# Experts' matrix products sized by slot counts that are made on the chip, in a layer of eight cores

## The edit

The first block's TensorE adds up this core's own routing masks in 16 matmuls; VectorE clips the count of each expert to the places that are left, and writes four numbers for each expert: the count of slots, at least 16, and for the second, third and fourth group of 128 slots either 512, where the group holds a slot, or 2. In the second block TensorE loads the four numbers of the next expert into registers once per expert and moves them to shape registers, and the matmuls of all experts but the first take their free size from there: the gate-up matmuls stream as many columns as there are slots, and the down matmuls of groups 1 to 3 stream 512 or 2 columns (group 0 always streams 512). Loads, gathers, evictions, the operations of VectorE and ScalarE, and the waits of the second block stay. The program is built with `Bacc` in place of `Bass`.

```diff
@@ -212,6 +213,7 @@
     s_gx = small("s_gx", (128, NO * 8), U32)
     s_w8 = small("s_w8", (128, NO * 8))
     s_cry = small("s_cry", (128, 128))
+    s_cnt = small("s_cnt", (128, 8 * E), U32)
     sc128 = float(ZDIM) ** -0.5
 
 
@@ -550,6 +552,9 @@
                     mm.then_inc(S("dn_pe"), 1)
                 elif what == "FB":
                     count_pe(t, 15)
+                    for k in range(NO):
+                        mm = t.matmul(pb[6][:, 0:E], s_onesb, s_masko[:, k, :], start=(k == 0), stop=(k == NO - 1))
+                    mm.then_inc(S("own_pe"), 1)
                     for k in range(NO):
                         if k == 0:
                             t.wait_ge(S("sg_act"), 1)
@@ -769,6 +774,24 @@
                     v.tensor_copy(s_ixf, s_ixo).then_inc(chain, 1)
                     n += 1
                     v.wait_ge(S("base_dve"), 1)
+                    v.wait_ge(S("own_pe"), 1)
+                    v.wait_ge(chain, n)
+                    v.tensor_scalar(s_sc[0], s_bse, -1.0, float(CAP), OP.mult, OP.add).then_inc(chain, 1)
+                    n += 1
+                    v.wait_ge(chain, n)
+                    v.tensor_tensor(s_sc[0], s_sc[0], pb[6][:, 0:E], OP.min).then_inc(chain, 1)
+                    n += 1
+                    v.wait_ge(chain, n)
+                    cnt8 = s_cnt.rearrange("p (e f) -> p e f", f=8)
+                    v.tensor_scalar(cnt8[:, :, 0], s_sc[0], 16.0, None, OP.max).then_inc(chain, 1)
+                    n += 1
+                    for q in range(1, 4):
+                        v.wait_ge(chain, n)
+                        v.tensor_scalar(s_sc[1], s_sc[0], 128.0 * q, 510.0, OP.is_gt, OP.mult).then_inc(chain, 1)
+                        v.wait_ge(chain, n + 1)
+                        v.tensor_scalar(cnt8[:, :, q], s_sc[1], 2.0, None, OP.add).then_inc(chain, 1)
+                        n += 2
+                    v.wait_ge(chain, n)
                     for b in range(2):
                         pos = pb[5 if b == 0 else 0][:, :].rearrange("p (j e) -> p j e", j=8)
                         pf = s_pf.rearrange("p (j e) -> p j e", j=8)
@@ -977,10 +1000,22 @@
                     t.wait_ge(S("gt_sb"), half)
                 t.transpose(pb[4][:, 0:128], s_gtraw.bitcast(F32), c_ident[:, :]).then_inc(S("gt_pe"), 1)
             t.wait_ge(S("gt_sb"), 2)
+            one = t.alloc_register("one")
+            t.reg_mov(one, 1)
+            regs = [t.alloc_register(f"cnt{f}") for f in range(4)]
+            shape = [[t.shape_register(4 * k + f) for f in range(4)] for k in range(3)]
+
+            def counts(ex):
+                t.reg_load(regs, s_cnt[0:1, 8 * ex:8 * ex + 4])
+                rest = [(one, one)] * 3
+                t.move_shape(shape[ex % 3][0:4], [[(one, regs[f])] + rest for f in range(4)])
+
             for sb in range(4):
                 rows_T(t, sb)
             for r in range(NU + 4):
                 ex, ic = divmod(r, 4)
+                if ic == 0 and ex + 1 < E:
+                    counts(ex + 1)
                 if r < NU:
                     if ic == 0:
                         t.wait_ge(S("et_act"), 4 * (ex + 1))
@@ -989,8 +1024,11 @@
                         t.wait_ge(S("es_dve"), r - 1)
                     for m in range(2):
                         for h in range(8):
-                            mm = t.matmul(GU[r % 2][m][:, :], s_wg[ex % 2][:, h, m * 512 + ic * 128:m * 512 + (ic + 1) * 128],
-                                          s_bufT[ex % 2][:, h, :], start=(h == 0), stop=(h == 7))
+                            out, rows = GU[r % 2][m][:, :], s_bufT[ex % 2][:, h, :]
+                            if ex:
+                                out, rows = (x.shape_from_register(shape[ex % 3][0]) for x in (out, rows))
+                            mm = t.matmul(out, s_wg[ex % 2][:, h, m * 512 + ic * 128:m * 512 + (ic + 1) * 128],
+                                          rows, start=(h == 0), stop=(h == 7))
                         mm.then_inc(S("eg_pe"), 1)
                 if r >= 4:
                     e, q = ex - 1, r - 4
@@ -1001,8 +1039,11 @@
                         if q:
                             t.wait_ge(S("eo_act"), 2 * q - 1 + d)
                         for i in range(4):
-                            mm = t.matmul(EO[d][:, :], s_eact[e % 2][:, i, ic * 128:(ic + 1) * 128],
-                                          s_wd[e % 2][:, i, d * 512:(d + 1) * 512], start=(i == 0), stop=(i == 3))
+                            out, cols = EO[d][:, :], s_wd[e % 2][:, i, d * 512:(d + 1) * 512]
+                            if e and ic:
+                                out, cols = (x.shape_from_register(shape[e % 3][ic]) for x in (out, cols))
+                            mm = t.matmul(out, s_eact[e % 2][:, i, ic * 128:(ic + 1) * 128],
+                                          cols, start=(i == 0), stop=(i == 3))
                         mm.then_inc(S("ed_pe"), 1)
                 if r + 4 < NU:
                     rows_T(t, r + 4)
```

And in the head of `build_program`:

```diff
-    nc = bass.Bass("TRN2", target_bir_lowering=False)
+    nc = Bacc("TRN2", target_bir_lowering=False)
```

More of the change, by code:

```diff
@@ L5 @@
 from concourse.bass import IndirectOffsetOnAxis
+from concourse.bacc import Bacc
 from concourse.bass_utils import run_bass_kernel_spmd
```

## The program it belongs to

```python
def reference(x, ...):                       # x: (8, 2048, 1024), one batch row per core
    xn = _layernorm(x, axis=-1)
    return x + _L0_attn_ref(xn, ...) + _L0_ffn_ref(xn, ...)

def _L0_ffn_ref(hidden_states, gate_w, shared_gate_w, shared_gate_up_w, shared_down_w, expert_gate_up_w, expert_down_w):
    TOP_K = 8
    CAPACITY = 512                           # E = 64 experts, T = 16384 tokens, H = 1024, I = 512
    ...
    w, idx = jax.lax.top_k(probs, TOP_K)
    ...
    e_flat = idx.reshape(-1)
    ...
    onehot = jax.nn.one_hot(e_flat, E, dtype=jnp.int32)
    pos = jnp.take_along_axis(jnp.cumsum(onehot, axis=0) - 1, e_flat[:, None], axis=1)[:, 0]
    slot = jnp.minimum(pos, CAPACITY)
    buf = jnp.zeros((E, CAPACITY + 1, H), x.dtype).at[e_flat, slot].set(x[tok])
    gu_e = jnp.einsum('ech,ehf->ecf', buf, expert_gate_up_w)
    act = _silu(gu_e[..., :I]) * gu_e[..., I:]
    out_e = jnp.einsum('eci,eih->ech', act, expert_down_w)
    y = out_e[e_flat, slot] * w_flat[:, None]
    y = jnp.where((pos < CAPACITY)[:, None], y, jnp.zeros_like(y))
    y = y.reshape(T, TOP_K, H).sum(axis=1)
    return (y + shared).reshape(B, S, H)
```

## Baseline

| | |
|---|---|
| time, median of 3 runs | 5038.15 us (5037.55 to 5049.52) |
| span of the profiled execution, slowest core (1) | 5080.9 us |
| span of core 0 | 5056.1 us |
| spans of cores 2 to 7 | 4798.9 to 4852.7 us |
| core 1, busy: TensorE matmul | 2951.1 us (58%) |
| core 1, busy: VectorE | 2337.9 us (46%) |
| core 1, busy: ScalarE | 1693.6 us (33%) |
| core 1, software DMA queue q0 (GpSimd's) | 331.13 MB, 41.6% of 16 engines' span |

### One profiled run, no edit

One profiled execution on the slowest core, in us unless ns is written; L12 is line 12 of the kernel. 1 busy time (PEld: TensorE's weight loads), 2 busy tenths in 40 slices (PEclk: granted clock), 3 DMA queues, 4 the chain that ended last, 5 costly groups with the idle time before them and its releaser, 6 DMA issues. The chain is left out here.

```text
span 5080.9 us, 47701 instructions; the slowest of 8 cores (4798.9 to 5080.9 us)
## 1 busy us (share of the span) xinstructions
PE 2951.1 (58%) x15040; PEld 1382.3 (27%) x15040; DVE 2337.9 (46%) x3693; ACT 1693.6 (33%) x2134; POOL 823.4 (16%) x768
## 2 busy tenths in 40 slices
PE   1366645946667678868876888344344434444444
PEld 1123312422333233333333333111211211221122
DVE  3412311147667688878887888301400410230033
ACT  2341001025556566656665666201100110110011
POOL 0001442022222122212221221211011001000000
PEclk8578867868888888888988898665566556656655
DMA  8779697279999999999998999433234133212221
GB/s 195 199 158 186 71 46 58 65 152 172 170 175 182 188 188 190 190 188 186 192 189 193 189 187 190 153 95 104 94 93 113 68 93 93 91 58 75 79 67 50
DMA packets 455190, 688.94 MB, mean 136 GB/s; under 512 B 143521, under 2 KB 222241, under 8 KB 454560
## 3 DMA queue, kind: packets, MB, share of 16 engines
q0 software_dynamic: 154080, 331.13, 41.6%
q1 hardware_dynamic: 252736, 266.39, 21.3%
q10 hardware_dynamic: 48128, 88.36, 5.0%
HBM read 833.77 MB, written 164.30 MB: 196 GB/s over the span
## 5 line engine op out<-in xcount | busy, mean ns | idle before, releaser
L992 PE MATMUL pb<-ar 128*128 128x512 bf16 x4096 | 1066.0, 420 | 503.9 <-DMA ar<-egu_w 409.8
L992 PEld LDWEIGHTS pb<-ar 128*128 128x128 bf16 x4096 | 421.2, 106 | 1045.1 <-issue 701.7
L1252 PE MATMUL pb<-ar 128*128 128x512 bf16 x800 | 342.9, 606 | 592.7 <-DMA ar<-mxwT_bf 592.7
L1004 PE MATMUL pb<-ar 128*128 128x512 bf16 x2048 | 490.3, 383 | 20.2 <-DVE ar L925 16.3
L874 POOL DMA_INDIRECT ar<-xn_own_d,ar x256 | 370.4, 1447 | 128.9 <-issue 68.6
L1172 DVE COPY ar<-pb 128x512 f32<-128x512 f32 x32 | 22.1, 692 | 769.9 <-PE pb L1155 769.9
L1031 ACT CAST ar<-pb 128x512 bf16<-128x512 f32 x512 | 287.2, 591 | 192.0 <-PE pb L1004 190.1
L1235 POOL DMA_INDIRECT ar<-out_all,s_gx x128 | 128.3, 1002 | 1343.7 <-PE pb L1155 1310.2
L1320 ACT ACTIVATE ar<-pb,s_mx_b 128x512 f32<-128x512 f32 x96 | 66.0, 687 | 815.0 <-PE pb L1252 710.4
L1078 DVE TENSOR_TENSOR ar<-ar 128x1024 f32<-128x1024 f32 x256 | 313.7, 1226 | 46.0 <-DVE ar L1074 45.9
L1068 DVE TENSOR_TENSOR ar<-ar 128x1024 f32<-128x1024 f32 x256 | 312.3, 1220 | 31.9 <-DMA ar<-BC_d 30.0
(11 more groups left out here) (166 smaller groups left out, 3265.7 us busy)
## 6 DMA issues: line engine op xcount, KB each, us to landing
ar<-egu_w POOLq DMA_DIRECT2D x64, 2048.0 KB
ar<-BC_d SPq DMA_DIRECT2D x128, 512.0 KB, 13.6
ar<-edown_w POOLq DMA_DIRECT2D x64, 1024.0 KB, 18.9
out_all<-ar ACTq DMA_DIRECT2D x256, 256.0 KB, 8.6
ar<-xr POOLq DMA_DIRECT2D x64, 512.0 KB, 13.8
ar<-mxwT_bf SPq DMA_DIRECT2D x100, 256.0 KB, 4.0
ar<-x_own SPq DMA_DIRECT2D x32, 512.0 KB, 11.5
ar<-sgu_w POOLq DMA_DIRECT2D x32, 512.0 KB, 10.2
```

What stands on the lines that cost most here:

```text
L992: mm = t.matmul(GU[r % 2][m][:, :], s_wg[ex % 2][:, h, m * 512 + ic * 128:m * 512 + (ic + 1) * 128], s_bufT[ex % 2][:, h, :], start=(h == ...
L1004: mm = t.matmul(EO[d][:, :], s_eact[e % 2][:, i, ic * 128:(ic + 1) * 128], s_wd[e % 2][:, i, d * 512:(d + 1) * 512], start=(i == 0), stop= ...
L1252: mm = t.matmul(pb[2 + q % 2][:, :], s_mxw[q % 2][:, h, :], s_mxT[:, h, :], start=(h == 0), stop=(h == 7))
```

## A guess before measuring

The prediction took the weight stream on full DMA engines to bound the experts' block of core 1, which with core 0 sets the end. Tail 7 us plus load-free experts 12 us, less 3 us, gave -16 us: 5022 us, range 4950 to 5062.

## Timing with the edit

Change in run time: -4.2%.

The change took 4827.09 us (median of 4 runs, 4805.32 to 4866.14) against 5037.85 us for the kernel before beside it: a ratio of 0.9584, 95% interval 0.9517 to 0.9651. In some executions the cores of one die run at a lower granted clock and take longer; the ratios leave these out, and a profile of such an execution is read on a core of the other die where that matters.

What follows compares the result with a forecast made beforehand.

Steps and rivals of the forecast that it cites:

- the sum: Core 1's path: tail about 7 us, experts waiting for no load 12 us, less 3 us for counts and register loads: about -16 us.
- faster by over 0.3%: Whole kernel: chance 0.50 for this outcome, against 0.35 for within 0.3% and 0.15 for slower.
- the prediction's mechanism: Experts' block: shorter matmuls mostly become longer weight waits; a shorter tail and some experts without load waits save about 16 us.
- about 680 us less of TensorE's work: Experts' block, core 1: about 11 us per expert less matmul time, nearly all turning into longer waits for weights.
- the third group of 128 slots: Down product, core 1: with some 256 slots per expert, groups 2 and 3 (counted from 0) fall away.
- cores 2 to 7 gain more: Whole kernel: these cores gain more than cores 0 and 1 but don't set the end; no size given.
- the 26.5 us per expert: Experts' block, core 1: the scan on VectorE, at about this time, comes next after the weight stream's 32 us per expert.
- The way to the other side: Experts' block: lower TensorE clock plus register loads; 1 us per expert adds 64 us, to about 5100 us; slower had chance 0.15.

## Afterwards

### Why the prediction was wrong

**The main cause.** The kernel got 4% faster because it was built with `Bacc`, which folds semaphore waits into the instructions behind them; instructions that only wait or signal fell from 10062 to 2561 on core 1. With the one line that picks `Bacc` changed and all matmuls left at 512 columns the kernel took 0.9651 and, in a second series, 0.9625 of the time before, where the whole change took 0.9584 and 0.9602. The folding itself was shown too: with waits put onto their operations by hand on four engines, and the old builder, the kernel took 0.9752 of the time before (95% interval 0.9628 to 0.9875). Beside the waits, the new builder left the instructions of every engine on core 1 as they were, in kind, number and order, but for one table load of ScalarE and some thirty register moves and branches. That TensorE's waits, which stayed apart in the kernel folded by hand, make up the rest is only argued, from the transposes below.

**The step that failed: the sum had no term for the builder.** The prediction went through the matmuls, the counts and the register loads, and passed over the diff's line that replaces `Bass` by `Bacc`. The sum of about -16 us held only what the shorter matmuls and their counts do; the term left out is worth about -180 us of 5038 us (0.9651 and 0.9625 of before give -176 and -189 us). So it was also wrong where to look: the prediction spoke of the experts' block alone, and the third block, where no line of source was changed, shrank from 1864.6 to 1707.4 us on core 1. The prediction gave a chance of 0.50 to "faster by over 0.3%", and the kernel did get faster; that it did so beyond what noise would hide is luck and not the prediction's mechanism, as only some 12 to 34 us (0.23 and 0.67%, two series) of the 211 us came from it.

**Why the third block gains and the experts' block does not.** The third block has long chains of short operations, in which one engine waits for another at each step. In one of them, a transpose of 0.3 us on TensorE and a copy of 0.2 us on VectorE take turns: 0.75 us a turn with both waits apart, 0.67 us with VectorE's folded, 0.61 us with both folded. So a wait that stands ahead of its operation costs about 0.07 us per hand-over here. Its 136 turns make 136 x 0.14 = 19 us. The profiles of before and after show the same on two other small loops of the block, the gated output (128 steps; four operations of VectorE and one of ScalarE behind a projection) and the output transposes (128 steps):

```profile
4000.32 0.29 DVE L1408 TENSOR_TENSOR ar<-pb,ar 128x128 f32<-128x128 f32 x1
...
4001.21 0.29 DVE L1410 TENSOR_TENSOR ar<-ar 128x128 f32<-128x128 f32 x1 [0.60 <-ACT ar L1334]
4001.60 0.29 DVE L1413 TENSOR_TENSOR ar<-ar 128x128 f32<-128x128 f32 x1
...
4002.39 0.29 DVE L1408 TENSOR_TENSOR ar<-pb,ar 128x128 f32<-128x128 f32 x1
```

```profile
3847.44 0.29 DVE L1449 TENSOR_TENSOR ar<-pb,ar 128x128 f32<-128x128 f32 x1
...
3848.20 0.29 DVE L1451 TENSOR_TENSOR ar<-ar 128x128 f32<-128x128 f32 x1 [0.47 <-ACT ar L1375]
3848.53 0.29 DVE L1454 TENSOR_TENSOR ar<-ar 128x128 f32<-128x128 f32 x1
...
3849.25 0.29 DVE L1449 TENSOR_TENSOR ar<-pb,ar 128x128 f32<-128x128 f32 x1
```

The first fence is before, the second after. A step takes 2.07 us before and 1.81 us after with the same four operations of 0.29 us; even two that follow each other on VectorE start 0.39 us apart before and 0.33 us after. 128 x 0.26 = 33 us. The output transposes went from 0.99 to 0.86 us a step, 17 us. These three loops are 69 us of the block's 157 us.

The traces show where the rest lies, if not loop by loop: the block alternates between projections (the stretches of the 800 matmuls with loaded weights) and attention with its output (from there to the last output transpose), and the attention stretches went from 826 to 694 us together, the projections from 937 to 915 us. On one chip the attention stretches took 827 us with all waits apart, 717 us with the waits of four engines folded by hand, and 694 us with the new builder. So folding by hand gives 110 of 133 us there; the other 23 us are what TensorE's waits would have to explain; in the third block 797 of them stood apart, and the new builder leaves 183.

In the experts' block the same folding happens, but gives nothing that the profiles show. On core 5 of one chip the block took 2057.7 us with its waits apart (and those of the third block folded), 2048.5 us with them folded by hand and 2066.6 us with the new builder, all with 512 columns. There the pace is the weight stream's: with the new builder alone TensorE sat idle ahead of its gate-up matmuls for 372 us in 1500 us on core 1, before for 348 us. That what is saved ahead of an operation becomes a longer wait for weights is read from this, and no run tests it further.

The Trainium skill, "Perfetto Trace Analysis", section "Identifying Dependency Chains", says that an instruction that waits on several engines may have EventSemaphore instructions ahead of it for the further conditions. The trace agrees: of the 2561 that stayed, 256 stand ahead of the scan operation on VectorE, which waits for VectorE's product and for ScalarE's exponential. It adds that with the old builder such instructions stood ahead of operations with a single wait as well, as at the copy in the loop of transposes; folding took 7501 away.

**What was right: the shorter matmuls save hardly any time.** The prediction said that about 680 us less of TensorE's work would turn into waits for weights, as the DMA engines were already full. TensorE's busy time fell by 542 us on core 1: the third group of 128 slots, which the prediction took as empty, held slots for 11 of the 63 experts whose matmuls were shortened, and more matmuls ran at the lower clock. The wait for gate-up weights grew from 283.8 to 464.9 us per 1500 us, with the DMA share at 1.00 before and 1.01 after and about 190 GB/s in both, and the experts' block shortened by 23 us. With the shorter matmuls written as constants and the old builder the kernel took 5124.48 us against 5123.67 us. On one chip the whole change and the new builder alone differed by 0.23%, some 12 us, near the 16 us of the sum, and the experts' block was 18 us shorter on core 1 and 5 us on core 0; two other measurements of the same two programs, each on its own chip, lie 0.67% apart, so no run measures this difference well enough to confirm the size. The prediction also said that cores 2 to 7 gain more without setting the end: on cores 4 to 7 the block was 12 to 45 us shorter, and the slowest core was 0 or 1 in every execution. One reading was loose: the 26.5 us per expert that it gave to the scan are all of VectorE's busy time; the scan's four operations are about 24 us of it.

**The way to the other side did not come.** The prediction feared that an idler TensorE would fall to its lower clock and cost 1 us per expert. The mean granted clock did fall, from 0.87 to 0.73 in the experts' block. In the timeline after a stop of 20.8 us for weights, the first 16 gate-up matmuls took 3.76 us, the next 2.00 us: the lower of the two levels (1.2 GHz), then the upper (2.4 GHz). At the lower level the halved matmuls take about as long as full ones at the upper (3.76 and 3.62 us), and before, with 512 columns, the first 16 after a stop of 4.5 us took 4.95 us. The block did not get longer, so neither the clock nor the one register load and move per expert cost anything like 1 us.

**What stays open.** The first block of core 1 was 72 us shorter in the first pair of profiles (1095.3 and 1023.1 us). On one chip it ended at 1074.1 us with the new builder and at 1058.1 us with the waits folded by hand, against 1085.7 and 1083.7 us in two kernels that left its waits apart; so 10 to 28 us go with the waits. A second profile of the new builder alone, on another chip, has 1044.7 us, 29 us less than the first. So single profiles of one program differ by that much in this block, and what else made the 72 us was not found.

### What to carry to other kernels

Read every line of a diff for what it does to the whole program: a change of builder, of wait placement or of synchronization style acts on every hand-over, and not only where the diff's subject is. Two numbers show it at once, the instruction count in the page's first line and the idle time between short operations that hand over to each other; price it as hand-overs on the critical chain times the difference per hand-over. And where the DMA engines are full in each stretch, as here, expect less matmul work to give little time: test it with constants before building the dynamic version.

### What the runs showed of the hardware

A wait that is an instruction of its own costs about 0.07 us at a hand-over between TensorE and VectorE (0.75, 0.67 and 0.61 us per turn with two, one and none apart), and about 0.06 us between two operations on VectorE of which the second waits for the first (starts 0.39 and 0.33 us apart). Matmuls whose size comes from a register ran at the speed of their columns: in the stretches read on core 1, 16 gate-up matmuls with some 250 slots took 1.80 to 2.00 us at the upper clock, where 256 columns written as a constant took 1.91 us and 512 columns 3.62 us.
